# Cosine self-attention by 64x64 weight matrices, with a new order of the turns and fewer spin products

### What does this kernel compute?

```python
y = _layer_norm(x, ln1_w, ln1_b)
q = jnp.tanh(jnp.einsum('btd,idh->btih', y, W_Q)) * (PI / 4)   # one number per row and head
k = jnp.tanh(jnp.einsum('btd,idh->btih', y, W_K)) * (PI / 4)
V = jnp.einsum('btd,idh->btih', y, W_V)
cos_KV = jnp.cumsum(jnp.cos(k) * V, axis=1)
sin_KV = jnp.cumsum(jnp.sin(k) * V, axis=1)
heads = jnp.cos(q) * cos_KV + jnp.sin(q) * sin_KV
denom = jnp.cos(q) * jnp.cumsum(jnp.cos(k), axis=1) + jnp.sin(q) * jnp.cumsum(jnp.sin(k), axis=1) + COS_EPS
x = x + jnp.einsum('dhi,btih->btd', W_O, heads / denom)
x = x + jnp.dot(jax.nn.gelu(jnp.dot(_layer_norm(x, ln2_w, ln2_b), W1) + b1), W2) + b2
```

### What does the change do?

The self-attention forms, for every batch and head, a 64x64 matrix of weights out of the turned queries and keys (cosine and sine parts, and a one-hot over batches and heads, so that one product makes the matrices of eight heads), masks it by the triangle, and multiplies the values by it. The values are copied out of their banks by ScalarE. The output weight is turned head by head by products with the identity, in two groups ahead of the second `turn_z` and two later. In cross-attention's last step VectorE scales the probabilities in place of GpSimd, and ScalarE reads the turned ones in place of VectorE. The first `turn_z` stands inside the branch. Of seventeen `spin` products fourteen are left: six, two, three and three instead of six, seven and four. Declarations of semaphores, the moved `turn_z` and the branch not taken are left out below.

```diff
@@ -335,9 +341,10 @@
         cwT = sb("cwT", [NE, TOK])
         with ExitStack() as before:
             sb = sb_in(before)
-            kv = sb("kv", [P, TT, 2, INNER])
+            values = sb("values", [P, TT, INNER])
+            weights = sb("weights", [P, TT, NH, L])
+            q_spread = sb("q_spread", [P, NH, L])
             woT = sb("woT", [P, JT, D])
-            hcos = sb("hcos", [P, JT, TOK])
...
@@ -478,7 +487,7 @@
 
             sp.wait_ge(av_done, TT)
             load_first(0, 0)
-            sp.wait_ge(csum_done, 2 * TT)
+            sp.wait_ge(heads_done, TT)
             load_second(0, 0)
             sp.wait_ge(m1_done, FT)
...
@@ -531,6 +540,11 @@
                                     pattern=[[1, P]], channel_multiplier=-1))
             link(pool.iota(places[:], pattern=[[1, P]], base=1, channel_multiplier=0, allow_small_or_imprecise_dtypes=True))
             link(pool.iota(iota_e[:], pattern=[[1, NE]], base=0, channel_multiplier=0, allow_small_or_imprecise_dtypes=True))
+            link(pool.memset(own[:], 0.0))
+            link(pool.memset(own[0:L, 0:1], 1.0))
+            link(pool.memset(own[L:P, 1:2], 1.0))
+            pool.tensor_tensor(fold[:], ident[:, 0:L], ident[:, L:P], ALU.add)
+            link(pool.tensor_tensor(tri_fold[:], tri[:, 0:L], tri[:, L:P], ALU.add))
             pool.sem_inc(consts, 1)
...
@@ -565,7 +579,7 @@
                                        ALU.mult, ALU.add).then_inc(mask_ready, 1)
                 high_keys(2)
                 high_keys(3)
-                for q in range(STEPS):
+                for q in range(STEPS - 1):
                     b = q // QUADS
                     for j in range(2):
                         pool.wait_ge(recip_ready, 2 * q + j + 1)
...
@@ -647,9 +661,10 @@
             for k in range(2):
                 last = pe.transpose(bank[7][0:1, k * P:(k + 1) * P], kept[:, k:k + 1], ident[:])
             last.then_inc(window_ready, 1)
+            spin(2)
             pe.wait_ge(ld_cols2, 64)
             pe.transpose(bank[PRO_BANK[G_COL]][:, 0:4 * DT], gb_rows[:], ident[0:4 * DT, 0:4 * DT]).then_inc(pro_done, 1)
-            spin(7)
+            spin(3)
             pe.wait_ge(z_lat_ready, 1)
             for d in range(DT):
                 for tt in range(TT):
@@ -666,7 +681,7 @@
                                          start=(d == 0), stop=(d == DT - 1))
                 last.then_inc(pro_done, 1)
 
-            spin(4)
+            spin(3)
             pe.wait_ge(pro_act, G_LAT + 1)
             pe.wait_ge(lat_half, 1)
             for n in range(QUADS):
...
@@ -802,6 +825,7 @@
                 attend(STEPS - 1)
                 pe.wait_ge(attn_ready, B)
                 output_projection(1)
+                turn_z(0, 0)
...
@@ -926,23 +951,18 @@
-
-            turn_z(0, 0)
-            pe.wait_ge(ld_awo, 16)
-            for g in range(JT // 2):
+            def turn_wo(g, to):
                 for j in range(2):
                     for d in range(DT):
-                        last = pe.transpose(bank[2 + g][:, (j * DT + d) * P:(j * DT + d + 1) * P],
-                                            aWO[:, d, (2 * g + j) * P:(2 * g + j + 1) * P], ident[:])
+                        for side in range(2):
+                            i = 2 * (2 * g + j) + side
+                            last = pe.matmul(bank[to][side * DH:(side + 1) * DH, (j * DT + d) * P:(j * DT + d + 1) * P],
+                                             aWO[:, d, :].rearrange("p (h i) -> p i h", i=NH)[:, i, :], ident[:], start=True, stop=True)
                 last.then_inc(wo_done, 1)
+
+            pe.wait_ge(ld_awo, 16)
+            turn_wo(0, 4)
+            turn_wo(1, 5)
 
 
             def self_values(tt, n, d):
@@ -953,16 +973,20 @@
 
             pe.wait_ge(ld_awv, 16 * DT)
             pe.wait_ge(zt_act, 1)
-            for d in range(DT):
-                self_values(0, 0, d)
             turn_z(0, 1)
-            self_values(0, 1, 0)
+            self_values(0, 0, 0)
             pe.wait_ge(zt_act, TT)
             for tt in range(TT):
                 for d in range(DT):
                     last = pe.matmul(bank[7][:, tt * 2 * NH:(tt + 1) * 2 * NH], zT[:, d, tt * P:(tt + 1) * P],
                                      qkg_cols[:, d, 0:2 * NH], start=(d == 0), stop=(d == DT - 1))
             last.then_inc(aqk_done, 1)
+            self_values(0, 0, 1).then_inc(av_done, 1)
+            self_values(0, 1, 0)
+            self_values(0, 1, 1).then_inc(av_done, 1)
+            self_values(1, 0, 0)
+            self_values(1, 0, 1).then_inc(av_done, 1)
+            self_values(1, 1, 0)
 
             def key_sums():
 
@@ -973,40 +997,53 @@
                                      tri[:], trig[:, :, tt, NH:2 * NH], start=True, stop=True)
                 last.then_inc(ksum_done, 1)
 
-            self_values(0, 1, 1).then_inc(av_done, 1)
+            def turn_own(of, ready, to, by, done):
+
+                pe.wait_ge(ready, 1)
+                for tt in range(TT):
+                    last = pe.matmul(to[tt * L:(tt + 1) * L, :], of[:, tt, :, :, :].rearrange("p b c i -> p (b c i)"), by,
+                                     start=True, stop=True)
+                last.then_inc(done, 1)
+
+            key_sums()
+            turn_own(k_own, k_own_ready, bank[6][:, 0:P], ident[:], kt_done)
+            self_values(1, 1, 1).then_inc(av_done, 1)
+            turn_own(q_own, q_own_ready, bank[7][:, 384:384 + L], fold[:], qt_done)
+            pe.wait_ge(v_read, 3)
+            turn_wo(2, 2)
+            pe.wait_ge(kt_read, 1)
             pe.wait_ge(wo_evac, 2)
             for n in range(2):
-                for d in range(DT):
-                    last = self_values(1, n, d)
-            last.then_inc(av_done, 1)
-            key_sums()
+                pe.wait_ge(q_spread_ready, n + 1)
+                for tt in range(TT):
+                    at = slice(tt * L, (tt + 1) * L)
+                    pe.matmul(bank[(4, 0)[n] + tt][:], kT_own[at, :],
+                              q_spread[at, n * NH // 2:(n + 1) * NH // 2, :].rearrange("p i t -> p (i t)"),
+                              start=True, stop=True).then_inc(weights_done, 1)
+            pe.wait_ge(v_read, 4)
+            turn_wo(3, 3)
+
+            def heads(tt, n):
+
+                pe.wait_ge(weights_ready, 2 * tt + n + 1)
+                for hp in range(n * HP // 2, (n + 1) * HP // 2):
+                    for b in range(2):
+                        for j in range(2):
+                            i = 2 * hp + j
+                            last = pe.matmul(bank[2 + 2 * tt + b][j * DH:(j + 1) * DH, hp * L:(hp + 1) * L],
+                                             values[b * L:(b + 1) * L, tt, i * DH:(i + 1) * DH], weights[b * L:(b + 1) * L, tt, i, :],
+                                             start=True, stop=True)
+                return last
+
             pe.wait_ge(wo_evac, 4)
-
-            def running(tt, c, banks):
-
-                for j in range(JT):
-                    last = pe.matmul(bank[banks[j // 4]][:, j % 4 * P:(j % 4 + 1) * P], kv[:, tt, c, j * P:(j + 1) * P], tri[:],
-                                     start=True, stop=True)
-                last.then_inc(csum_done, 1)
-
-            def turn_cq(tt):
-                pe.wait_ge(cqr_ready, tt + 1)
-                for c in range(2):
-                    last = pe.transpose(bank[6][:, (tt * 2 + c) * P:(tt * 2 + c + 1) * P], cqr[:, tt, c, :], ident[:])
-                last.then_inc(cqt_done, 1)
-
-            pe.wait_ge(kv_ready, 1)
-            running(0, 0, (4, 5))
-            pe.wait_ge(kv_ready, 2)
-            running(0, 1, (0, 1))
-            turn_cq(0)
-            turn_cq(1)
-            pe.wait_ge(kv_ready, 4)
-            running(1, 0, (2, 3))
-            pe.wait_ge(head_mul, 1)
-            running(1, 1, (4, 5))
-            for tt in range(TT):
-                pe.wait_ge(heads_ready, tt + 1)
+            pe.wait_ge(v_read, 4)
+            heads(0, 0)
+            heads(0, 1).then_inc(heads_done, 1)
+            heads(1, 0)
+            heads(1, 1).then_inc(heads_done, 1)
+            for tt in range(TT):
+                pe.wait_ge(heads_act, tt + 1)
+                pe.wait_ge(heads_dve, tt + 1)
                 for j in range(JT):
                     if tt == 1 and j == JT - 2:
                         turn_z(1, 0)
@@ -1310,6 +1347,11 @@
                         if fill[0] == "k":
                             read_keys(n)
                         n += 1
+                act.wait_ge(pv_done, STEPS - 2)
+                for j in range(2):
+                    act.wait_ge(t_done, 2 * (STEPS - 1) + j + 1)
+                    act.activation(pT[:, (STEPS - 1) % 2, j, :, :], bank[2 + j][:, 0:WIDE].rearrange("p (k n) -> p k n", n=P),
+                                   ACT.Copy).then_inc(t_evac, 1)
                 read_attended(B - 1)
 
             def full_path():
@@ -1401,16 +1443,31 @@
```

(144 more changed lines are left out.)

### What does the profiler show before the change?

The page is one execution under the profiler, slowest core; times in us unless marked ns, Lnnn a source line. Parts: engine busy times, 40 slices in busy tenths (PEclk is TensorE's granted clock), DMA queues, the critical chain, the costliest instruction groups (busy, mean ns, idle before and its releaser), DMA issues.

```text
span 246.9 us, 4999 instructions
## 1 busy us (share of the span) xinstructions
PE 236.1 (96%) x1914; PEld 202.1 (82%) x1914; DVE 140.3 (57%) x356; ACT 112.0 (45%) x255; POOL 60.3 (24%) x91
## 2 busy tenths in 40 slices
PE   7999999999999999999899599999999999999993
PEld 6899767787787787678765598899998999999992
DVE  3688666545444454552338985322447766776672
ACT  1468621442332323241050100845952887878860
POOL 2559453334443333333130001511300000000000
PEclk9999999999999999999999979999999999999998
DMA  5976000000000000039351405071026588888501
GB/s 153 329 263 208 3 4 0 3 0 3 0 3 0 4 0 3 0 83 317 124 173 11 162 0 170 5 294 43 4 100 241 167 261 262 288 261 304 164 3 46
DMA packets 20863, 27.51 MB, mean 111 GB/s; under 512 B 5464, under 2 KB 16480, under 8 KB 20832
## 3 DMA queue, kind: packets, MB, share of 16 engines
q1 hardware_dynamic: 20624, 27.02, 33.3%
q10 hardware_dynamic: 208, 0.09, 0.1%
HBM read 26.84 MB, written 0.26 MB: 110 GB/s over the span
## 4 chain that ended last, share of the span: by engine, by line
PE 82%; DVE 10%; DMA 3%; ACT 1%; issue 1%; POOL 1%; SPq 1%; DVEq 0%; ACTq 0%
PE bank L724 12%; PE bank L1083 10%; PE bank L715 10%; PE bank L1157 9%; PE bank L774 6%; PE bank L753 5%; PE bank L739 5%; PE bank L1024 3%; PE bank L1051 3%; PE bank L684 3%; DVE kv L1767 3%; PE bank L1058 3%; PE bank L1031 3%; PE bank L988 2%; DMA keys<-in_ctx 2%; PE bank L1013 2%
## 5 line engine op out<-in xcount | busy, mean ns | idle before, releaser
L573 POOL TENSOR_SCALAR p_sb<-p_sb,rrec 128x320 f32<-128x320 f32 x32 | 34.4, 1087 | 52.9 <-DVE rrec L1598 52.9
L1287 ACT ACTIVATE p_sb<-s_sb,nmax_s 128x320 f32<-128x320 f32 x32 | 17.7, 555 | 39.9 <-DVE nmax_s L1584 39.9
L1083 PE MATMUL bank<-xg,eW 128*128 128x128 f32 x224 | 26.2, 275 | 0.0
L1083 PEld LDWEIGHTS bank<-xg,eW 128*128 128x128 f32 x224 | 25.6, 192 | 0.3 <-issue 0.3
L1609 DVE COPY v_ctx<-bank 128x512 f32<-128x512 f32 x16 | 11.1, 692 | 22.8 <-PE bank L724 22.8
L1584 DVE CUSTOM_DVE_ANT_0 s_sb<-bank,neg_mask 128x320 f32<-128x320 f32 x32 | 14.4, 488 | 10.5 <-PE bank L739 10.3
L1443 ACT ACTIVATE hT<-bank,vec_cols 128x128 f32<-128x128 f32 x56 | 18.4, 365 | 3.6 <-PE bank L1083 1.6
L715 PE MATMUL bank<-xT_high,Wk_high 128*128 128x256 f32 x80 | 17.7, 302 | 0.5 <-ACT kT L1274 0.5
L1886 DVE TENSOR_TENSOR eW_low<-eW,eW_high 128x2048 fp32r<-128x2048 f32 x7 | 16.0, 2292 | 3.6 <-ACT eW_high L1449 3.6
L1591 DVE COPY pT<-bank 128x384 f32<-128x384 f32 x32 | 16.3, 551 | 3.1 <-PE bank L753 3.1
L1914 DVE TENSOR_TENSOR h_low<-hT,h_high 128x512 fp32r<-128x512 f32 x14 | 9.7, 692 | 11.8 <-ACT h_high L1461 11.8
(11 more groups left out here) (229 smaller groups left out, 492.9 us busy)
## 6 DMA issues: line engine op xcount, KB each, us to landing
eW<-in_L_ffn_W SPq DMA_DIRECT2D x16, 1024.0 KB, 5.2
aW<-in_L_attn_W SPq DMA_DIRECT2D x2, 1024.0 KB, 7.1
Wq<-in_L_xattn_Wq SPq DMA_DIRECT2D x2, 512.0 KB, 6.7
Wk<-in_L_xattn_Wkv SPq DMA_DIRECT2D x2, 512.0 KB, 7.9
keys<-in_ctx SPq DMA_DIRECT2D x4, 256.0 KB, 4.4
Wv<-in_L_xattn_Wkv SPq DMA_DIRECT2D x1, 1024.0 KB, 7.9
Wout<-in_L_xattn_Wout SPq DMA_DIRECT2D x1, 1024.0 KB, 8.7
aWV<-in_L_attn_W_V SPq DMA_DIRECT2D x2, 512.0 KB, 4.8
```

Of the source, the lines that this page charges most:

```text
L573: pool.tensor_scalar(here, here, rrec[:, j:j + 1], None, ALU.mult).then_inc(p_scaled, 1)
L1083: last = pe.matmul(bank[f % 4][:, 0:tokens], eW1[k][:, d, f * P:(f + 1) * P], tokens_in[:, d, :], start=(d == 0), stop=(d == DT - 1))
L1287: act.activation(p_sb[:, b % 2, j, data_cols(b)], s_sb[:, j, :], ACT.Exp, bias=nmax_s[:, j:j + 1], scale=-1.0, accum_out=rsum[:, n:n + 1]) ...
```

### How fast was the old version?

| | before |
|---|---|
| median of 3 runs | 249.29 us (248.88 to 250.0) |
| the profiled execution, its span | 248.73 us, 246.9 us |
| mean granted clock of TensorE | 0.989 |
| busy: TensorE, its weight loads | 236.1 us (96%), 202.1 us (82%) |
| busy: VectorE, ScalarE, GpSimd | 140.3, 112.0, 60.3 us |
| chain that ended last | TensorE 82%, VectorE 10%, DMA 3%, ScalarE 1% |

### Faster or slower?

The kernel now needs 1.0% less time.

| | before | after |
|---|---|---|
| median of 15 runs each | 248.94 us (246.78 to 250.99) | 246.23 us (245.0 to 247.48) |
| the profiled execution, its span | 248.73, 246.9 us | 246.05, 244.3 us |
| mean granted clock of TensorE | 0.989 | 0.996 |
| busy: TensorE, VectorE, ScalarE | 236.1, 140.3, 112.0 us | 234.2, 131.3, 115.1 us |

The ratio to the kernel before is 0.9895, 95% interval 0.9868 to 0.9923: 2.7 us less.

What follows compares the result with a forecast made beforehand. One chain alternating between TensorE and VectorE bounds cross-attention's end to the MLP. Output product near 145 us instead of 147.6, MLP near 152.9 instead of 155.22: 2.3 us less, so 247.0 us, between 245.2 and 249.2.

Steps and rivals of the forecast that it cites:

- The angles 1.6 us sooner: Self-attention: the second turn comes behind only two groups of output-weight turns, so the angles start about 1.6 us sooner.
- The key sums 0.6 us sooner: Self-attention: six value products at about 0.9 us hold the key sums back, so only 0.6 us is won there.
- Denominators 2 us, spreading and weights 3 us, last turn and its read 1.6 us: Self-attention after the key sums: denominators and queries about 2 us, spreading and weights about 3, last turn and read 1.6.
- The heads at 1.1 us a group, 4.4 us: Before the output product: four heads groups about 1.1 us each, 32 small passes priced from 35 to 88 ns, lower end.
- The running sums were priced at 5.46 us as work: Old self-attention: four running products of 128x128 removed, 5.46 us for two of them, with their multiplications behind.
- VectorE out of its branch sooner, 0.4 us: Before the first residual add: leaving the branch earlier hides VectorE's 2.85 us idle, worth about 0.4 us.
- What leaves the stretch leaves the whole: Cross-attention's end to the MLP: savings should come off the whole, as TensorE is 96% busy and the expert stage follows.
- The prologue would not move: Prologue: should not move, because its queries have slack behind the context's loads.
- The way to slower: 64-row products don't overlap, strided weight reads are slow; turns and heads double, 6 us more, about 252.5 us; slower 0.12.

### Why the prediction came out right in its total, and which steps missed

The forecast was 247.0 us, 2.3 us less, by a shorter chain between cross-attention and the MLP; measured were 246.23 us against 248.94, a ratio of 0.9895 (0.9868 to 0.9923). The main cause is the one that it named, the new self-attention: alone it took 245.07 us, ratio 0.9876 (0.9798 to 0.9954), while the other parts of the change alone measured 1.0021 (0.9986 to 1.0056), no gain. In that kernel the stretch from the output projection to the MLP takes 31.75 us instead of 35.47: its chain is shorter, and TensorE's clock no longer falls in it (1.00 over the stretch, where it was 0.95). That the sum came so near is in part luck, since two of its terms were wrong in opposite ways: the key sums came about 1 us later than forecast, the heads cost 2.3 us less.

- **The angles 1.6 us sooner: missed.** The step was that the second turn of the normalized rows, behind only two groups of turns of the output weight, brings the angles of the sines and cosines 1.6 us forward. They started at 129.86 us against 130.34, 0.48 sooner. TensorE idled 1.53 us behind the first turn, which now is its last work inside the branch, so the weight's turns began at 124.98 against 124.23; and ScalarE copied a group of the turned weight (0.60 us) before it read the rows. The profile shown has the longest such wait: with the same program up to the heads and a wait of 0.95 us the angles came 1.17 us sooner than before, and with the first turn put back behind the branch 1.35 us sooner (that kernel took 245.4 us).
- **The key sums 0.6 us sooner: missed**, as it hung on the step before. They came at 134.64 us against 134.26, behind the six value products, which took 5.2 us where 5.4 were forecast (in the two other kernels just named they came 0.32 and 0.50 us sooner than before). Even so VectorE took up the denominators at 135.20 us, where it took them up at 136.56: before, its round of keys times values stood in front of them.
- **Denominators 2 us, spreading and weights 3 us, last turn and its read 1.6 us: right.** They measured 1.8, 3.2 and 1.9 us.
- **The heads at 1.1 us a group, 4.4 us: mis-sized.** The four groups took 2.10 us. A pass costs 16.4 ns where four neighbours lie in four quarters of the array, and 39 ns where they lie in one (the same products in that order: 4.99 us); there they also write one bank, which no run holds apart. The price was taken from cross-attention's passes of half the array's columns (35 ns), which can lie two at a time, where the heads lie four. The Trainium skill says under "Key Properties" in "TensorEngine Tiling (Array Packing)" that tiles operate independently, so that different ones can load weights and multiply in parallel; the trace agrees, at 2.4 times.
- **The running sums were priced at 5.46 us as work, and their clock was not seen.** 32 like passes took 3.81 us just before; the later ones ran at a granted clock of 0.69, behind 2.79 us in which TensorE waited for VectorE. The kernel before with the other parts of the change and with twelve unread products in that gap ran these passes in 3.84 us; its stretch from the output projection to the MLP was 1.27 us shorter than without the products, and its ratio to the kernel before was 0.9943 (0.9911 to 0.9975) where it was 1.0021. In the new self-attention alone that stretch is 3.72 us shorter than before. So by the traces about a third of its gain is a clock that no longer falls, and the rest the shorter chain. The times leave the share open. By the ratios it is nearer two thirds, with wide intervals. By the executions of the kernel before with a clock of 0.994 or more it is 1.4 of 3.6 us: their median is 247.26 us, that of all 19 is 248.65; whether something else differed in them as well is not shown.
- **VectorE out of its branch sooner, 0.4 us: no gain by itself.** The first normalized rows were ready at 121.2 us instead of 123.4, and the turn came 0.9 us sooner, but TensorE's own way out took that back. It is not without worth: VectorE's way out took 2.85, 3.3 and 4.66 us in three executions that still had it on the path, and the longest held the first turn back by 1.25 us. The Trainium skill says in "Runtime: NRT & Kernel Launch", under "Instruction fetch mechanics", that a taken branch out of the loaded pages stalls on a fetch. The runs show the idle time, not its cause: in the kernel before the instruction queues moved four packets within VectorE's 2.85 us, but in the changed kernel none within TensorE's 1.53 us.
- **What leaves the stretch leaves the whole: nearly.** The MLP came 3.19 us sooner and the profiled span was 2.6 us shorter. The rest was lost among the experts, 0.34 us of it at a weight that landed after 6.74 us; ScalarE waited 7.0 us in all for these weights, against 2.9 before. The new self-attention alone lost nothing there. The sum also went from 2.6 us at the output product to 2.3 us at the MLP without a term for it; measured were 3.4 and 3.2 us.
- **The prologue would not move: right.** The queries started at 8.87 us against 8.77, and cross-attention ended within 0.3 us of where it had.

The way to slower (turns and heads at double price, 6 us on the sum of 247.0, which is 253.0 and not the 252.5 forecast) did not come: a group of turns took about 1 us, as estimated. Even with the heads at 4.99 us one run took 248.08 us, not above the median before.

### What carries over to other kernels?

Compare a row's price with that of its like elsewhere in the same trace: where equal passes cost more, look at the granted clock and at the idle time before them, and count that as part of what the change removes. Deal small products out over the quarters of the array in turn, not quarter by quarter. An engine that leaves a branch sooner helps only if the engine that waits for it doesn't then pay for its own way out. And a profile is one execution: the same wait was 0.95 us in one trace and 1.53 us in another, so look at it in several before you draw on its size.

### What did the runs show of the hardware?

In the profile of the kernel before, TensorE's idle 2.79 us was followed by a granted clock of 0.69 over 5.5 us; with the gap filled by 24 unread passes it stayed at 1.00, which is 2.4 GHz. Passes of 64 columns in float32, each on a quarter of the array, cost 16.4 ns with the quarters in turn and 39 ns with neighbours in one quarter and one bank. Behind its last work in a branch VectorE idled 2.85 to 4.93 us and TensorE 0.44 to 1.53 us, differently from one execution to the next.
